# First half's transposes, statistics and first layer norm moved behind steps of the last LSTM slots

## What was changed

Eight groups, those of rounds 0 and 1 (the first half batch), are transposed during the LSTM, behind six of the last turns, into gate banks that have just been read. ScalarE copies each group unscaled to `x1`, between a step's gates and its tanh; VectorE takes the statistics from there, and both scale `x1` in place. The normalisation of round 0 is done before the last steps have ended, `agg_out(0, 0)`, `normalise(0, 3)` and `agg_out(0, 1)` stand on ScalarE ahead of the last tanh, and round 1's factors are computed while round 0's products run. Round 0 aggregates in banks 0 to 3. The early additions to `x_res` of the second half come three steps sooner, and the step that ends the first half's last slot no longer puts off its sum. Everywhere the layer norm's ready signal is now given by the last factor, not by the first scaled tile. The core of the diff (the rest splits functions, renames semaphores and carries the last point to the second layer norm):

```diff
+
+EARLY_ROUNDS = 2
+EARLY = {(0, FIRST_P4 + 5): (0, 1), (1, FIRST_P4 + 4): (2,), (0, FIRST_P4 + 6): (3,),
+         (1, FIRST_P4 + 5): (4,), (0, FIRST_P4 + 7): (5,), (1, FIRST_P4 + 6): (6, 7)}
...
+
+def early_bank(s, k, c):
+
+    return 1 + c if (s, k) == (1, NSTEP - 2) else 4 * s + c
+
+
+def early_before(s, k):
+
+    return max(EARLY[(s, k - 1)]) + 1 if (s, k - 1) in EARLY else 0
...
+
+        def unscaled(r, q, k):
+
+            return x1[:, (r * Q + q) * GB + k, :] if r < EARLY_ROUNDS else bank[q][:, k * P:(k + 1) * P]
...
+                if early_before(s, k):
+                    pe.wait_ge(raw_out, early_before(s, k))
...
                                        wb(hs_lo[:, s, :], p), False, True,
                                        None if c else (w.h_ready, k)).then_inc(w.gate_done, 1)
 
-            def to_nat(r, q):
+            def to_nat(n, b):
                 for k in range(GB):
-                    last = nc.tensor.transpose(bank[q][:, k * P:(k + 1) * P],
-                                               column(x_res, (r * Q + q) * GB + k), ident[:, :])
+                    last = nc.tensor.transpose(bank[b][:, k * P:(k + 1) * P], column(x_res, n * GB + k), ident[:, :])
                 last.then_inc(res_t_done, 1)
 
             for s, k in turns():
-                if (s, k) == (1, NSTEP - 1):
-                    pe.wait_ge(win[0].gate_read, gates_before(0, NSTEP))
-                    sums_ready(pe, 0)
-                    for q in range(Q):
-                        to_nat(0, q)
                 window_step(s, k)
+                for c, n in enumerate(EARLY.get((s, k), ())):
+                    b = early_bank(s, k, c)
+                    if n == 0:
+                        sums_ready(pe, 0)
+                    pe.wait_ge(win[b // 4].gate_read, gates_before(s, k) + c + 1 if b // 4 == s else
+                               gates_before(0, NSTEP))
+                    to_nat(n, b)
+
+            def agg_bank(r, q):
+                return bank[q if r == 0 else 4 + q]
 
             def aggregate(r, q):
                 pe.wait_ge(*x1_ready(r, q))
-                if r:
+                if r == 0:
+                    pe.wait_ge(raw_out, EARLY_ROUNDS * Q)
+                    pe.wait_ge(win[0].gate_read, gates_before(0, NSTEP))
+                elif r == 1:
+                    pe.wait_ge(w1_read, HC * (3 if q < 2 else 2) + q % 2 + 1)
+                else:
                     pe.wait_ge(w1_read, r * (HC * Q) + HC * (q // 2 * 2 - Q) + q % 2 + 1)
-                else:
-                    pe.wait_ge(win[1].gate_read, gates_before(1, NSTEP))
                 for k in range(GB):
-                    last = nc.tensor.matmul(bank[4 + q][:, k * P:(k + 1) * P], x1[:, (r * Q + q) * GB + k, :],
+                    last = nc.tensor.matmul(agg_bank(r, q)[:, k * P:(k + 1) * P], x1[:, (r * Q + q) * GB + k, :],
                                             ahatT[:, :], start=True, stop=True)
                 last.then_inc(agg_done, 1)
 
             def first_product(r, q, alone=False):
-                if q < 2:
+                if r == 0:
+                    pe.wait_ge(agg_ready, q + 1)
+                    pe.wait_ge(win[1].gate_read, gates_before(1, NSTEP))
+                elif q < 2:
                     pe.wait_ge(agg_ready, r * Q + (Q if q else 1))
                 elif q == 3 and not alone:
                     pe.wait_ge(agg_ready, r * Q + (Q + 2))
@@ -456,19 +488,32 @@
                     nc.tensor.matmul(bank[(4 if q in (0, 3) else 6) + h][:, :], w1T[:, h, :], aggT[:, q, :],
                                      start=True, stop=True).then_inc(w1_done, 1)
 
+            def first_round():
+                aggregate(0, 0)
+                aggregate(0, 1)
+                first_product(0, 0)
+                first_product(0, 1)
+                aggregate(0, 2)
+                aggregate(0, 3)
+                first_product(0, 2)
+                first_product(0, 3, True)
+
...
                     if r < ITERS - 1:
-                        pe.wait_ge(*x1_ready(r, q))
-                        if q == 0:
-                            sums_ready(pe, (r + 1) // 2)
-                        to_nat(r + 1, q)
+                        if r == 1:
+                            pe.wait_ge(agg_ready, q + 1)
+                        else:
+                            pe.wait_ge(*x1_ready(r, q))
+                        if r == 1 and q == 0:
+                            sums_ready(pe, 1)
+                        to_nat((r + 1) * Q + q, q)
 
                 for q in range(2):
                     nat(q)
                     aggregate(r, q)
-                if r:
+                if r > 1:
                     first_product(r - 1, 2)
                     first_product(r - 1, 3)
                 nat(2)
@@ -478,7 +523,8 @@
                 first_product(r, 0)
                 first_product(r, 1)
 
-            for r in range(ITERS):
+            first_round()
+            for r in range(1, ITERS):
                 norm_round(r)
...
                 act.wait_ge(w.cell_ready, k + 1)
                 nc.scalar.activation(gg[:, s, 0:n], cell[:, s, 0:n], ACT.Tanh).then_inc(w.tanh_ready, 1)
 
-            for s, k in turns():
-                window_step(s, k)
+            def raw_group(n, b):
+                act.wait_ge(res_t_done, n + 1)
+                nc.scalar.activation(x1[:, batches(n), :].rearrange("p b d -> p (b d)"), bank[b][:, :],
+                                     ACT.Copy).then_inc(raw_out, 1)
 
             def agg_out(r, q):
                 act.wait_ge(agg_done, r * Q + q + 1)
-                nc.scalar.activation(aggT[:, q, :], bank[4 + q][:, :], ACT.Copy).then_inc(agg_ready, 1)
+                nc.scalar.activation(aggT[:, q, :], bank[q if r == 0 else 4 + q][:, :],
+                                     ACT.Copy).then_inc(agg_ready, 1)
 
             def w1_out(r, q):
                 for h in range(HC):
@@ -607,33 +660,56 @@
                 for k in range(GB):
                     c = q * GB + k
                     last = nc.scalar.activation(
-                        x1[:, r * Q * GB + c, :], bank[q][:, k * P:(k + 1) * P], ACT.Identity,
-                        bias=lnsm[:, 0, 7, c:c + 1], scale=lnsm[:, 0, 4, c:c + 1])
+                        x1[:, r * Q * GB + c, :], unscaled(r, q, k), ACT.Identity,
+                        bias=lnsm[:, r % 2, 7, c:c + 1], scale=lnsm[:, r % 2, 4, c:c + 1])
                 last.then_inc(x1_act, 1)
+
+            for s, k in turns():
+                window_gates(s, k)
+                for c, n in enumerate(EARLY.get((s, k), ())):
+                    raw_group(n, early_bank(s, k, c))
+                if (s, k) == (1, FIRST_P4 + 5):
+                    ln_root(0, ln_var, ln_sd)
+                if (s, k) == (1, NSTEP - 1):
+                    agg_out(0, 0)
+                    normalise(0, 3)
+                    agg_out(0, 1)
+                window_tanh(s, k)
+                if (s, k) == (0, NSTEP - 1):
+                    normalise(0, 1)
+                elif (s, k) == (1, NSTEP - 2):
+                    normalise(0, 2)
+
+            ln_root(1, ln_var, ln_sd, 1)
+            w1_out(0, 0)
+            agg_out(0, 2)
+            normalise(1, 1)
+            agg_out(0, 3)
+            w1_out(0, 1)
+            normalise(1, 2)
+            w1_out(0, 2)
+            w1_out(0, 3)
 
             def norm_round(r):
                 agg_out(r, 0)
-                if r:
+                if r > 1:
                     normalise(r, 2)
                 agg_out(r, 1)
-                if r:
+                if r > 1:
                     w1_out(r - 1, 2)
                 normalise(r, 3)
-                if r:
+                if r > 1:
                     w1_out(r - 1, 3)
                 agg_out(r, 2)
                 agg_out(r, 3)
                 if r < ITERS - 1:
-                    ln_root(r + 1, ln_var, ln_sd)
+                    ln_root(r + 1, ln_var, ln_sd, (r + 1) % 2)
                 w1_out(r, 0)
                 if r < ITERS - 1:
                     normalise(r + 1, 1)
                 w1_out(r, 1)
 
-            ln_root(0, ln_var, ln_sd)
-            normalise(0, 1)
-            normalise(0, 2)
-            for r in range(ITERS):
+            for r in range(1, ITERS):
                 norm_round(r)
             for q in (2, 3):
                 w1_out(ITERS - 1, q)
...
+                dve.wait_ge(ready, count)
+
+            ln = Steps(dve, ln_step)
+
+            def raw_stats(*groups):
+                for n in groups:
+                    dve.wait_ge(raw_out, n + 1)
+                    ln_stats(ln, n, lambda k: unscaled(n // Q, n % Q, k))
+
+            def normalise(r):
+                for k in range(GB):
+                    last = V.tensor_scalar(x1[:, r * Q * GB + k, :], unscaled(r, 0, k), lnsm[:, r % 2, 4, k:k + 1],
+                                           lnsm[:, r % 2, 7, k:k + 1], ALU.mult, ALU.add)
```

(117 more changed lines are left out.)

## What the kernel has to compute

```python
h = relu(einsum('ts,bsh->bth', adj, x @ Wg0 + bg0))
h = relu(einsum('ts,bsh->bth', adj, h @ Wg1 + bg1))
for p in range(1, 5):
    nw = T // p
    wins = h[:, :nw * p].reshape(B * nw, p, H)
    last = lstm_last(Wih[p-1], Whh[p-1], bih[p-1], bhh[p-1], wins)   # gates i, f, g, o
    h = h.at[:, arange(nw) * p + p - 1].set(last.reshape(B, nw, H))
x = layernorm(x + h)                       # over channels
A_hat = (A + I) * dinv[:, None] * dinv[None, :]
agg = einsum('nm,bmd->bnd', A_hat, x).reshape(-1, D)
h = relu(batchnorm(agg @ W1.T + b1, g1, be1))    # statistics over all 8192 rows
out = batchnorm(h @ W2.T + b2, g2, be2)
out = layernorm(x + out.reshape(B, T, D))
```

## Where the time went without the edit

| | before |
|---|---|
| time, median of 3 runs (lowest to highest) | 446.9 us (446.24 to 447.14) |
| profiled execution: time / span | 446.37 us / 444.4 us |
| mean granted TensorE clock | 0.987 |
| TensorE busy | 414.0 us (93%) |
| VectorE busy | 335.1 us (75%) |
| ScalarE busy | 302.3 us (68%) |
| chain that ended last | PE 74%, DVE 12%, ACT 11% |

### Its profile

One profiled execution on the slowest core, in us unless ns is written; L12 is line 12 of the kernel. 1 busy time (PEld: TensorE's weight loads), 2 busy tenths in 40 slices (PEclk: granted clock), 3 DMA queues, 4 the chain that ended last, 5 costly groups with the idle time before them and its releaser, 6 DMA issues.

```text
span 444.4 us, 5702 instructions
## 1 busy us (share of the span) xinstructions
PE 414.0 (93%) x2082; PEld 329.6 (74%) x2082; DVE 335.1 (75%) x725; ACT 302.3 (68%) x530; POOL 13.6 (3%) x20
## 2 busy tenths in 40 slices
PE   8999999997999999999999999999289998998891
PEld 8998999976787789989888887888266653443671
DVE  5687777767778778686876878887757877687986
ACT  1566666687767777676766656764568995991995
POOL 2810000000000000000000000000000000000000
PEclk9999999999999999999999999999799999999997
DMA  8230200018000000000000000000000000000135
GB/s 317 100 96 1 96 2 0 1 25 354 0 0 2 1 0 1 0 1 0 1 1 0 2 0 1 0 1 1 0 0 2 1 1 0 0 0 0 70 121 189
DMA packets 5642, 15.44 MB, mean 35 GB/s; under 512 B 752, under 2 KB 752, under 8 KB 5232
## 3 DMA queue, kind: packets, MB, share of 16 engines
q1 hardware_dynamic: 5472, 14.83, 8.9%
q10 hardware_dynamic: 144, 0.26, 0.2%
HBM read 10.90 MB, written 4.19 MB: 34 GB/s over the span
## 4 chain that ended last, share of the span: by engine, by line
PE 74%; DVE 12%; ACT 11%; issue 1%; DMA 1%; ACTq 0%; DVEq 0%
PE bank L330 16%; PE bank L331 16%; PE bank L334 16%; PE bank L338 10%; PE bank L502 6%; PE bank L456 6%; PE bank L441 3%; ACT x L674 2%; DVE lnst L852 2%; PE bank L422 2%; DVE cell L738 1%; DVE hT L743 1%; ACT gi L529 1%; ACT gg L544 1%; ACT outT L659 1%
## 5 line engine op out<-in xcount | busy, mean ns | idle before, releaser
L330 PE MATMUL bank<-h_hi,lw_lo 128*128 128x512 f32 (+1 forms) x182 | 71.3, 392 | 3.2 <-ACT go L529 3.0
L331 PE MATMUL bank<-h_hi,lw_hi 128*128 128x512 f32 (+1 forms) x182 | 70.6, 388 | 0.0
L334 PE MATMUL bank<-h_lo,lw_hi 128*128 128x512 f32 (+1 forms) x182 | 70.6, 388 | 0.0
L586 ACT ACTIVATE gg<-cell 128x512 f32<-128x512 f32 (+1 forms) x50 | 30.6, 613 | 47.7 <-DVE cell L810 35.5
L529 ACT ACTIVATE gi<-bank,lbias 128x512 f32<-128x512 f32 (+1 forms) x66 | 44.1, 668 | 7.9 <-PE bank L334 6.3
L331 PE MATMUL bank<-hs_hi,lw_hi 128*128 128x512 f32 (+1 forms) x128 | 48.9, 382 | 0.0
L330 PE MATMUL bank<-hs_hi,lw_lo 128*128 128x512 f32 (+1 forms) x128 | 48.9, 382 | 0.0
L334 PE MATMUL bank<-hs_lo,lw_hi 128*128 128x512 f32 (+1 forms) x128 | 48.7, 380 | 0.0
L529 ACT ACTIVATE go<-bank,lbias 128x512 f32<-128x512 f32 (+1 forms) x66 | 44.6, 676 | 0.0
L529 ACT ACTIVATE gg<-bank,lbias 128x512 f32<-128x512 f32 (+1 forms) x66 | 44.3, 671 | 0.0
L330 PEld LDWEIGHTS bank<-h_hi,lw_lo 128*128 128x128 f32 x182 | 34.2, 188 | 12.1 <-ACT go L529 3.2
(11 more groups left out here) (108 smaller groups left out, 754.1 us busy)
## 6 DMA issues: line engine op xcount, KB each, us to landing
x_res<-xs_dram SPq DMA_DIRECT2D x2, 2048.0 KB, 9.4
out_dram<-x SPq DMA_DIRECT2D x16, 256.0 KB, 2.0
xt_in<-xT_dram SPq DMA_DIRECT2D x15, 256.0 KB, 3.6
lw_raw<-lw_dram SPq DMA_DIRECT2D x1, 1536.0 KB, 8.6
mats<-mats_dram SPq DMA_DIRECT2D x1, 384.0 KB, 5.0
xt_in<-xT_dram ACTq DMA_DIRECT2D x1, 256.0 KB, 3.9
mats<-mats_dram SPq DMA_DIRECT2D x1, 256.0 KB, 3.7
lw_raw<-lw_dram SPq DMA_DIRECT2D x1, 256.0 KB, 5.4
```

Of the source, the lines that this page charges most:

```text
L330: nc.tensor.matmul(out, lw_lo[:, wk, cols], hi, start=start, stop=False)
L331: nc.tensor.matmul(out, lw_hi[:, wk, cols], hi, start=False, stop=False)
L334: return nc.tensor.matmul(out, lw_hi[:, wk, cols], lo, start=False, stop=stop)
L586: nc.scalar.activation(gg[:, s, 0:n], cell[:, s, 0:n], ACT.Tanh).then_inc(w.tanh_ready, 1)
```

## Timing with the edit

New time over old: 0.9933, so faster.

The changed kernel took 443.57 us (median of 5 runs, 441.38 to 443.92) against 446.24 us (445.54 to 447.14) of the kernel before. The ratio is 0.9933, with a 95% interval of 0.9903 to 0.9962: about 3.0 us faster (2.7 us by the two medians). The profiled execution took 443.91 us, its span is 442.1 us.

A forecast was written before the change was run, and what follows sets the result against it. The prediction took TensorE to bound the last LSTM slots and ScalarE the rounds behind them: 446.9 us, less 11.5 there, plus 2.0 for transposes and 1.0 for a late cell and bubbles, gives 438.4 us, range 436.0 to 441.5.

The forecast's parts named there:

- The sum: LSTM end and rounds, kept on ScalarE: 446.9 us less 11.5, plus 2.0 and 1.0, gives 438.4 us.
- the term for the rounds: Behind the last LSTM step: 8.6 us of ScalarE idle time filled and 2.90 us of scaling moved ahead, 11.5 us less.
- the terms against it: Costs put back: 2.0 us for added transposes in the TensorE-bound LSTM, 1.0 us for a late cell and bank bubbles.
- nearly all of which gets work: Between 312.5 and 330 us ScalarE idles for 8.6 us, and nearly all of that was to be filled with work.
- four more groups of transposes: In the TensorE-bound LSTM: added transposes cost 1.95 us, going by the 16 already there; 2.0 in the sum.
- a late cell: In the last LSTM turns: a cell finishing late, allowed 1.0 us together with bubbles around bank reuse.
- bubbles around banks in the second round: In the second round: bubbles around bank reuse, allowed 1.0 us together with a late cell in the last turns.
- fit mostly into its idle third: In the LSTM: ScalarE's eight added copies, about 5.0 us, mostly fit into the third of time it idles.
- The strongest way to the slow side: In the LSTM: added ScalarE work delays each cell and TensorE, adding 10.7 us, to 449.1 us; chance of slower 0.04.

## Looking back

### Why the prediction was wrong

The direction was right, and so was the mechanism of the gain: the serial stretch behind the last LSTM step went away, and TensorE's wait of 8.31 us in it with it. The time was forecast at 438.4 us and measured at 443.57; the forecast gain of 8.5 us came as 3.0. The sum took 11.5 us off the rounds (from the read of the last LSTM gate to the last copy of a first product) and put 3.0 us back. In the traces the rounds gained 7.5 us and the LSTM (from the first product with a step's h to that last gate read) gave 5.9 us of them back, and this is why so little was left. Against the sum, the term for the rounds missed by 4.0 us and the terms against it by 2.9 us.

**The larger miss, 4.0 us: the rounds became 7.5 us shorter, from 60.38 to 52.84 us, and not 11.5.** The prediction took 8.6 us of ScalarE's idle time and 2.9 us of scaling off there. The scaling was right: ScalarE's work in this stretch fell by 2.79 us. Of the idle time only 4.75 us went, from 12.69 to 7.94. "nearly all of which gets work" is the step that failed: in the first 17.5 us behind the last gate read ScalarE's idle time fell from 8.6 to 3.1 us, and behind them it rose by 0.8 us. It rests on ScalarE setting the pace of the rounds, because it is busy for 27.34 of 30.00 us before; but TensorE is busy for 29.96 us in the same window. Two parts of the 4.0 us are measured:

- TensorE's clock, 1.7 us. TensorE waits 2.60 us for ScalarE before the third group's first product, and is then granted 0.50 of the full clock, so eight matmul instructions take 5.37 us instead of 3.60. With 11 matmuls of zeros in this gap, and nothing else changed, the clock stayed at 1.00, the products started at the same moment, and the rounds were 1.7 us shorter (51.14 against 52.84 us), at 442.15 us in all. The prediction priced gaps by their length alone. The clock does not fall in every execution. In the trace of a kernel whose last LSTM step waits for no copies, it stayed up behind a gap of 2.59 us. Of the 15 executions of the three kernels with this gap left empty, 11 had a mean clock of 0.989 to 0.991, as the two traces in which it fell; all 20 executions of the four kernels with work in the gap had 0.992 to 0.996. The Trainium skill says in "TensorE: Matmul & The Clock Gate", section "What's actually happening", that the window in which activity is watched runs on by itself, so where a kernel's matmuls fall in it differs from run to run; that agrees with a gap of 2.6 us that dropped the clock in one trace and, 2.59 us long, did not in another.
- The late start of the next transposes, 0.8 us. They stood behind the products that waited. With three groups of them in the gap instead of zeros, the rounds took 50.34 us, another 0.8 us less.

No run shows what the other 1.5 us are. The trace shows ScalarE waiting 3.5 us for aggregates, up to 0.8 us at a time, most of it in the second round, where banks are shared by aggregates and first products. On TensorE it shows waits of 0.43 us for a group scaled by ScalarE and of 0.27 and 1.13 us for groups scaled by VectorE; the last, at 356.40 us, comes before the last round's aggregates, where the kernel before had no wait for VectorE. An estimate from TensorE's side agrees with the miss: the forecast rounds, 61.07 - 11.5 = 49.6 us counted to the end of the last copy, leave TensorE 2.2 us of idle time beside its work there, 47.3 us in the trace in which the clock stayed up behind the empty gap. It idled for 4.5 us, 2.2 more, and the fallen clock cost 1.7.

**The other miss, 2.9 us: the LSTM took 5.9 us more, from 204.82 to 210.70 us, and not 3.0.** The prediction put 2.0 us against this, for four more groups of transposes, and 1.0 us for a late cell and for bubbles around banks in the second round, all of it counted here. The transposes take 4.81 us against 1.95, so 2.9 us more, 0.9 over the forecast. The waits are the rest: TensorE, which waited once, for 0.8 us, in this stretch before, now waits for another 3.10 us. Three waits, 1.69 us, come before transposes that are written into a bank which ScalarE must first read; 1.41 us come before the last LSTM step, which waited for the copies of two groups although they lie in banks it doesn't write. The step of the prediction that failed here reads "fit mostly into its idle third": ScalarE has the time on average, but the copies, table loads and gate reads stand in one queue, and TensorE now waits for single places in it.

- With the wait of the last step alone taken away, the LSTM took 0.84 us less; with the root alone replaced by a copy, 1.38 us less. With both, and the gap in the rounds filled by transposes, 2.24 us less. What stays above the kernel before is 3.64 us, about the two waits for gates, 0.57 + 0.43 us, and the 2.9 us of transposes.
- The strongest way to the slow side, all of ScalarE's added work on the chain for 10.7 us, did not come true. Its table loads were counted as two and are three, 3.84 us, of which 1.38 us reached the LSTM's end. "ScalarE: Activation LUTs" in the Trainium skill, section "What ACT_TABLE_LOAD costs", gives 1283 ns for a load, which these traces show as 1.28 us, and about 1380 ns more for a drain. The trace disagrees on the second: the load at 297.46 us begins 0.02 us after the activation before it has ended, and the next activation begins as the load ends.

With the last step's wait and the root's table loads gone and three groups' transposes in the gap, the kernel took 440.12 us, 1.4% or 6.3 us under the kernel before and inside the forecast range. It leaves the first root out, though, so it prices the costs and is no kernel to keep. In the LSTM and the rounds together it is 4.75 us under the changed kernel, of the 6.8 us that the two terms missed by; the other 2.1 us are the 1.5 us of the rounds that no run took away and 0.6 us in the LSTM. The stretch behind the rounds, which the sum left alone, is 0.43 us shorter; the same code took 71.10 to 72.02 us there in seven traces, so this says nothing of the change.

### What to carry to other kernels

Work that is moved into a stretch bound by one engine costs that engine twice: the work itself, and the waits around it, because the helper's spare time is an average and its work stands in one queue. Price each move by the latency at the place where it is put (is the bank already read, does the next step really need this semaphore), not by the idle share of the helper. Keep the sum on every engine that is nearly full, not on one: here TensorE was busy for 29.96 of 30.00 us where the sum was kept on ScalarE, at 27.34. And when a long gap is closed, look at the gaps that remain: one of 2.6 us cost 1.7 us more through TensorE's clock, and useful work of a later round fits into it.

### What the runs showed of the hardware

- Going from the gates' functions to the root and back cost three table loads of 1.28 us, not two: one for the root, one for the tanh, one for the sigmoid behind it, although steps elsewhere alternate both functions with no load between them. A tanh as the first function after a root is here followed by a load for the sigmoid.
- A gap of 2.6 us on TensorE was enough, in two traces of three, for the granted clock to go to 0.50; in the changed kernel's it was back at 1.00 from 332 us on. With transposes or matmuls of zeros put into the gap, it did not fall in any of four traces.
- The same code ahead of the LSTM's first product with a step's h took up to 2 us more or less from one traced execution to another (that product started at 107.24 to 109.43 us), as much as the costs looked for here. Stretches between fixed instructions agreed far better: in the four traces that have the changed kernel's LSTM it took 210.66 to 210.70 us, and its rounds 52.83 to 52.84 us in the two traces where the clock fell.
